# Where the feed-forward part's first loads stand in the queue at the end of attention

**Profiler page.** How to read it: one execution, slowest core, us unless ns; L and a number is a source line. 1 busy time by engine, 2 the same in 40 slices (tenths; PEclk the granted TensorE clock), 3 DMA queues, 4 the chain that set the end, 5 groups by cost and what they waited for, 6 DMA issues and landing times.

```text
span 1767.8 us, 27388 instructions
## 1 busy us (share of the span) xinstructions
PE 1669.0 (94%) x9384; PEld 1336.3 (76%) x9384; DVE 1174.1 (66%) x2758; ACT 986.7 (56%) x2289; POOL 420.2 (24%) x638
## 2 busy tenths in 40 slices
PE   5799997899999999999999879999999999999999
PEld 3688765667676767776676648888899999999998
DVE  5899776676676767676766555867665656565643
ACT  4788743777676766776667573634343434342422
POOL 6688520313131221313131122010101010101010
PEclk8999998899999999999999989999999999999999
DMA  6122233333434434343333713486646464646451
GB/s 281 72 95 75 94 116 99 97 96 96 106 94 112 105 83 117 97 120 83 93 96 73 240 54 110 160 302 263 249 167 239 167 247 163 259 166 255 162 197 66
DMA packets 61827, 254.82 MB, mean 144 GB/s; under 512 B 10580, under 2 KB 15956, under 8 KB 45944
## 3 DMA queue, kind: packets, MB, share of 16 engines
q1 hardware_dynamic: 61688, 253.06, 43.8%
HBM read 153.93 MB, written 48.23 MB: 114 GB/s over the span
## 4 chain that ended last, share of the span: by engine, by line
PE 72%; DVE 12%; ACT 6%; DMA 4%; SPq 3%; issue 2%; POOL 1%; DVEq 0%; ACTq 0%; POOLq 0%
PE psum L82 20%; PE psum L83 19%; PE psum L84 19%; PE psum L1616 3%; PE psum L1599 3%; PE psum L1644 3%; DVE psum L1147 2%; ACT psum L1384 2%; DMA k_stack<-k_maxima 1%; SPq L914 1%; ACT k_exps L1394 1%; SPq L922 1%; DMA k_stack<-k_samples 1%; ACT k_samples L1411 1%; DVE k_samples L1188 1%
## 5 line engine op out<-in xcount | busy, mean ns | idle before, releaser
L1384 ACT ACTIVATE psum<-psum,b_mx 128x512 f32<-128x512 f32 (+3 forms) x512 | 260.6, 511 | 227.0 <-DVE b_mx L1147 225.1
L1147 DVE CUSTOM_DVE_ANT_0 psum<-psum,b_mask 128x512 f32<-128x512 f32 (+3 forms) x512 | 247.8, 505 | 206.8 <-PE psum L1599 203.9
L2443 ACT ACTIVATE k_act<-k_stack_f,k_smalls 128x512 f32<-128x512 f32 x112 | 81.0, 723 | 336.1 <-DVE k_stack_f L2231 336.1
L1394 ACT ACTIVATE k_exps<-psum 128x512 f32<-128x512 f32 (+1 forms) x384 | 205.3, 536 | 10.8 <-PE psum L1616 10.8
L1616 PE MATMUL psum<-k_stack 98*128 98x512 f32 (+3 forms) x512 | 158.2, 351 | 32.7 <-ACT k_exps L1394 18.0
L2084 POOL TENSOR_SCALAR k_result<-k_result,k_pb 128x512 f32<-128x512 f32 x32 | 59.9, 1887 | 455.4 <-DVE k_result L2150 455.4
L2210 DVE TENSOR_TENSOR k_act_lo<-k_act,k_act_hi 128x512 fp32r<-128x512 f32 x112 | 77.4, 691 | 130.2 <-ACT k_act_hi L2446 130.1
L1599 PE MATMUL psum<-k_stack 96*128 96x512 f32 (+3 forms) x512 | 159.6, 354 | 1.4 <-ACT psum L1384 1.4
L82 PE MATMUL psum<-k_act_hi,k_w_hi 128*128 128x512 f32 x384 | 150.9, 393 | 1.0 <-DVE k_act_lo L2210 0.6
L83 PE MATMUL psum<-k_act_lo,k_w_hi 128*128 128x512 f32 x384 | 150.6, 392 | 0.0
L84 PE MATMUL psum<-k_act_hi,k_w_lo 128*128 128x512 f32 x384 | 150.3, 391 | 0.0
(11 more groups left out here) (365 smaller groups left out, 4568.9 us busy)
## 6 DMA issues: line engine op xcount, KB each, us to landing
k_stack<-w_factors SPq DMA_DIRECT2D x35, 1792.0 KB, 7.3
k_stack<-k_samples SPq DMA_DIRECT2D x384, 128.0 KB, 2.4
k_weights<-w_factors SPq DMA_DIRECT2D x17, 1792.0 KB, 7.8
x<-k_tokens SPq DMA_DIRECT2D x10, 1024.0 KB, 3.9
k_tokens<-x SPq DMA_DIRECT2D x8, 1024.0 KB, 4.8
d<-k_result SPq DMA_DIRECT2D x32, 256.0 KB, 2.5
k_raw<-x SPq DMA_DIRECT2D x8, 1024.0 KB, 4.8
k_raw<-d SPq DMA_DIRECT2D x8, 1024.0 KB, 6.9
```

What stands on the lines that cost most here:

```text
L1147: last = dve.tensor_tensor_reduce(got, got, mask[:, S - width:S], -INV_SQRT_DH, -2.0 * MASKED, ALU.add, ALU.min, mx[n % 2][:, h, t:t + 1])
L1384: act.activation(sc(n, u)[:, at:at + width], sc(n, u)[:, at:at + width], ACT.Exp, bias=mx[n % 2][:, h, t:t + 1], scale=-1.0, accum_out=sum ...
L1394: act.activation(exps[n % 2][:, h, at:at + width], by_key(n, u)[:, 0:width], ACT.Exp, scale=INV_SQRT_DH).then_inc(k_act, 1)
L2443: act.activation(act_f[:], whole_tile, ACT.Gelu, bias=small(smalls, "b1", 2 * pair % M + second)).then_inc(pair_gelu, 1)
```

**Starting point.**

- time, median of 3: 1768.92 us (1768.24 to 1771.46)
- the profiled execution: 1769.55 us, its span 1767.8 us
- TensorE busy: 1669.0 us, 94% of the span
- VectorE busy: 1174.1 us, 66%
- ScalarE busy: 986.7 us, 56%
- mean DMA rate: 144 GB/s

**Task.**

```python
scores = jnp.einsum('bhqd,bhkd->bhqk', Q, K) / np.sqrt(D_HEAD)
scores = jnp.where(causal, scores, -jnp.inf)
attn = jax.nn.softmax(scores, axis=-1)
ctx = jnp.einsum('bhqk,bhkd->bhqd', attn, V)
...
attn_out = ctx @ Wo + bo
x1 = x + attn_out
h2 = layernorm(x1, gamma2, beta2)
ff = jax.nn.gelu(h2 @ W1 + b1, approximate=False) @ W2 + b2
x2 = x1 + ff
return x + g * (x2 - x)
```

**Modification.** The loads of the first sample are issued in slot 30, behind the queries and keys of the first two heads of group 31, where all three weight loads stood before; they had been issued at the end of slot 29. The first half of W1 is issued in slot 31 behind the second half's maxima of group 30, the first quarter of W2 at the end of slot 31, the second half of W1 in slot 32 behind the last maxima. VectorE's four sums of the first sample stood in the steps 0 to 3 of slot 31, one in each; now two are in step 2 and two in step 3.

```diff
                 if 0 <= n + 1 < GROUPS:
                     stack_rows(n + 1, (0, 1))
+                if n == GROUPS - 2:
+                    first_after()
+                if n in (GROUPS - 1, GROUPS):
+                    after("w1", n - GROUPS + 1)
...
-                if n == GROUPS - 2:
-                    after("weights")
...
                 if 0 <= n + 1 < GROUPS:
                     stack_rows(n + 1, (2, 3))
-                if n == GROUPS - 3:
-                    first_after()
+                if n == GROUPS - 1:
+                    after("w2")
...
             if n == GROUPS - 1:
-                if u < J:
-                    if u == 0:
+                if u in (2, 3):
+                    if u == 2:
                         dve.wait_ge(sample_ld, 32)
-                    dve.tensor_tensor(first[:, u, :], first[:, u, :], first_d[:, u, :], ALU.add).then_inc(mid_set, 1)
+                    for j in (2 * (u - 2), 2 * (u - 2) + 1):
+                        dve.tensor_tensor(first[:, j, :], first[:, j, :], first_d[:, j, :], ALU.add).then_inc(mid_set, 1)
...
-        def after(at):
-            if at == "weights":
+        def after(at, n=None):
+            if at == "w1":
                 attention["projected"](sp)
-                for n in range(2):
-                    sp.dma_start(w1_raw[n], io["w1"][:, :, n * FF // 2:(n + 1) * FF // 2]).then_inc(w1_ld[n], 16)
-                    if n == 0:
-                        attention["split"](sp)
-                        sp.dma_start(w2_raw[0], io["w2"][:, 0:QUARTER, :]).then_inc(w2_ld[0], 16)
+                sp.dma_start(w1_raw[n], io["w1"][:, :, n * FF // 2:(n + 1) * FF // 2]).then_inc(w1_ld[n], 16)
+            if at == "w2":
+                attention["split"](sp)
+                sp.dma_start(w2_raw[0], io["w2"][:, 0:QUARTER, :]).then_inc(w2_ld[0], 16)
```

**Outcome.** Change in run time: -0.44%.

The kernel takes 1762.3 us (median of 14 runs) against 1769.63 us before (14 runs). The ratio is 0.9956 with a 95% interval of 0.9942 to 0.9970, so 7.8 us less on 1769.63, between 5.3 and 10.3. The two profiled executions differ by only 3.2 us in their spans (1767.8 and 1764.6), because the one after the change was 3.39 us behind before the change begins to act: TensorE's transpose of group 29's first maxima, which nothing in the change can touch, comes at 970.00 us before and at 973.39 after. In the six traces of this case it lies between 969.19 and 974.63; where that spread comes from was not tried. So the traces are compared from that transpose on.

A forecast was written before the change was run, and what follows sets the result against it. The prediction took TensorE to set the pace of the attention groups and to bound the stage after them. Its terms, 7.95 + 1.1 - 0.5, gave about 8.6 us less: 1760.3 us, range 1756 to 1765.

The forecast's parts named there:

- the wait for maxima behind the weights: Near the end of group 30, TensorE's weight loads wait 9.0 us behind 5 MB; after the change no wait beyond 1 us.
- 1.1 us for the part of the lower clock: Behind the late batch issued at 1010.37, some 2.2 us at 1.2 GHz cost about 1.1 us more, to be won back.
- the first term: Excess of 7.95 us in SyncE's issues of successive groups' same batch, 28.85 against 20.90 us, expected to be saved.
- 0.5 us for the first sample's sums: VectorE's same sums, now pairwise right ahead of TensorE's transposes, charged as an estimated loss of 0.5 us.
- The strongest way to the other side: First weights and 1 MB load each hold a last-group batch 6.3 us: 12.6 against 8.6 won, 1773 us; slower 0.04.

**Why the prediction was right in its sum, and which of its steps were off.**

The main cause of the measured 7.8 us is the place of 5 MB of weight loads in the one queue that carries all transfers. Before, they stood ahead of small transfers that TensorE and VectorE needed soon after. TensorE stood still 5.84 us for rows of maxima, VectorE 5.31 us for a store that frees its output buffer. With only the weight loads moved, the stretch from group 29's first maxima to the first store of the last sample's attention result shrinks from 96.01 to 89.55 us; with the whole change to 89.01.

The prediction expected 8.6 us less and 1760.3 us; 1762.3 was measured. Step by step:

- It took the wait for maxima behind the weights as what sets the pace at that place, and expected it to vanish with only 2 MB of the first sample ahead. That held: the second scoring of group 30 starts without waiting for a transfer.
- It priced this at 7.95 us, the distance of one group's second maxima to the next one's in SyncE's issues less that of the group before. By TensorE's own transposes of these maxima the distance was 29.16 us (978.74 to 1007.90) and is now 22.17 (982.13 to 1004.30): 6.99 us. The term was about 1 us too large, because it took 20.90 us as the normal distance; this slot also carries the output projection, and takes 22.17 without the wait. The trace of before could have shown it: one sample earlier the slot at this place took 25.19 us (887.34 to 912.53), the one ahead of it 22.74 (864.60 to 887.34).
- It added 1.1 us for the part of the lower clock that lies behind that distance. That step failed. With the weight loads alone moved, the stretch from group 30's second maxima to the first sample's transposes runs at full clock, yet falls only from 7.35 to 7.19 us: 0.16. Before, TensorE was busy in all of the 7.35 us; at full clock it is busy in 5.67 of the 7.19 and waits the other 1.52 for ScalarE's exponentials. The clock gave back 1.68 us, and the wait for ScalarE took nearly all of it. What the lower clock did cost lies inside the first term: from the start of group 30's held second scoring to the transpose of its second maxima the same instructions took 1.56 us (1006.34 to 1007.90) and now take 0.76 (1003.54 to 1004.30). The shortfalls of the granted clock over 1005 to 1055 us still add up to 20.4 us at 1.2 GHz, as before; they lie in other windows now, in two of which VectorE (9.79 of 10 us) or ScalarE (9.67) is the busiest engine.
- It charged 0.5 us for the first sample's sums, moved two by two right ahead of TensorE's transposes of that sample. No such cost shows: from the kernel with the weights alone moved to the whole change, the same stretch falls from 7.19 to 6.78 us, 0.41 less. The sample's loads and its sums move together there; the sums were not moved alone.
- It did not see that 0.56 us are given back after those transposes (50.76 us from them to the last sample's first store before, 51.32 after and with the weights alone moved). Of this, 0.37 us lie between group 31's second maxima and the transposes back of the first sample (8.60 us before, 8.97 after), where TensorE is busy nearly throughout. The clock does it, and not the loads that now run there: the mean granted clock is 0.71 before and 0.68 after, and with the three weight loads issued together the same work takes 10.00 us at 0.61, with hardly a transfer under way (DMA share 0.09). The other 0.19 us follow behind it, at 0.87 against 0.93; their cause was not tried.
- It named the maxima alone. The store of d was held as well: with the weights issued right behind group 30's first maxima, these came in time and the kernel still became 0.7% slower, as VectorE waited 16.46 us for that store. The change gained because it moved the weights behind both; that the place chosen for the maxima also cleared the stores was luck as far as the prediction goes. What clearing the stores alone would bring was not tried.
- The strongest way to the other side, that the moved weights would hold the maxima of the last group, did not come: the longest such wait is 1.36 us, against 1.30 before. It is no empty danger: with the three moved loads issued together it is 4.49 us, and the stretch 92.29 instead of 89.01.

The sum of the measured terms is 6.99 us for the wait, 0.57 up to the sample's transposes, less 0.56 after them: 7.00, all of it ahead of a stage that TensorE fills, and within the timed interval of 5.3 to 10.3. That the sum of 8.6 came so near is partly luck: the wait and the clock were put about 1 us too high each and the time given back at the end was missed, while 0.5 us were charged where 0.41 were won.

The Trainium skill, in "DMA: Bandwidth & Descriptors", section "Queues, rings and completion order", says that on each DMA engine the descriptors of a ring are consumed in ring order. The traces agree: with the weights put right behind group 30's first maxima, the store issued behind their 5 MB took 18.19 us to land, where the median of the stores of d between 960 and 1080 us is 2.4 us in the kernel before.

**What to carry to other kernels.**

Before a large load is put into a queue, list every small transfer that follows it there until it has drained, stores that free a buffer included, and what each holds up; curing one of two waits at the cost of the other gains nothing. Place large loads right behind the small ones, one in each gap: here, by one trace of each, 5 MB together in the right gap brought 3.72 us, one by one 7.00. Take the normal length of a pipeline slot from a slot with the same side work, not from the one before it.

**What was not expected of the hardware.**

The low level of TensorE's clock was not saved with the idle time that went before it: 20.4 us at 1.2 GHz over 1005 to 1055 us in both kernels, at other places. Where it falls decides what it costs: 4.7 us of it behind group 30's second maxima (1007.90 to 1012.60) cost 0.16 us in all, while 0.37 us were lost to a mean clock of 0.68 instead of 0.71 where TensorE was busy 8.5 of 8.97 us. With the sample's 2 MB put ahead of the weights, and the weights left where they were, the wait for the maxima grew by 5.12 us (10.96 less 5.84). With the weights put right behind group 30's first maxima, issued from 996.77 us, the store behind their 5 MB landed only at 1016.98, which is 259 GB/s for those 5.24 MB; what slowed them was not tried. The fullest 10 us of the windows looked at moved 419 GB/s (1015 to 1025 us, with the change's three weight loads issued together):

```profile
1015.00:1025.00 10.00, 6.68 (x35) 4.09 (x33) 8.90 (x29) 9.17 (x27) 3.33 (x7) 0.81 1.02 419
```

The Trainium skill, in "DMA: Bandwidth & Descriptors", section "Specifications", states 435 GB/s as the ceiling of the fabric; the measured rate lies just under it.
